# Deformable convolution with attention: the image is projected by all nine tap matrices ahead of the sampling

### What is the reference?

```python
# layer 0
offset = conv2d(gn(x), offset_w) + offset_b              # 18 numbers for each pixel
p  = p0 + pn + offset                                    # 9 places for each pixel
q  = floor(p)                                            # corners, clipped to the 58 x 58 padded image
g_lt = (1 - (py - qlt_y)) * trunc(1 - (px - qlt_x))      # two corners only where px is whole,
g_rb = (1 - (qrb_y - py)) * trunc(1 - (qrb_x - px))      # the other two
g_lb = (1 - (py - qlt_y)) * (1 - (qrb_x - px))           # elsewhere
g_rt = (1 - (qrb_y - py)) * (1 - (px - qlt_x))
x_off = g_lt * x[lt] + g_rb * x[rb] + g_lb * x[lb] + g_rt * x[rt]
x = x + conv2d(x_off (9 samples a pixel), conv_w, stride 3)
# layer 1
t = tokens(x)
t = t + softmax(causal(q k^T) * 128**-0.5) v             # of layernorm(t)
t = t + experts(layernorm(t))
```

### Which lines change?

The normalised image is now multiplied by all nine matrices before it is sampled. Two image rows (116 padded pixels) make one of 28 row tiles: three matmuls of 116 x 128 by 128 x 384 fill three banks, ScalarE evicts them, and six DMAs store the 116 x 9 rows of 512 B, each of them twice, in a table of nine planes in DRAM. A plane is laid out by diagonals, so that one gather of 1 KB still brings the two pixels of a sample. Image 0's row tiles are all done before the first step; those of image b+1 are spread over steps 5 to 21 of image b, one tile in steps 7 to 12 and two in the others. The samples are scaled and completed as before, but then VectorE sums the nine of them by one reduce and adds the tokens. The transposes, their evictions, the products and the shift matmul are gone; gather buffers come free when the sum is done. Their bank joins the ring of banks (four for three). The exponential moves from the beginning of a step to the end of the one before; the image's load goes to SyncE's queue and from step 12 to 22; the index work is spread over steps 12 to 17 (from 15 to 17).

```diff
+ROW_TILES = H // 2
+ROW_COLS = 2 * WP
+ROW_STEPS = [s for s in range(5, 22) for _ in range(1 if 7 <= s <= 12 else 2)]
...
+    tap_table = [nc.dram_tensor(f"tap_table{r}", (TAPS * PLANE + 1, C), F32, kind="Internal").ap() for r in range(2)]
...
+            def store_rows(k, n):
+
+                at = ROW_TILES * k + n
+                after(rows_ev, PIECES * (at + 1))
+                for j in range(2):
+                    y = 1 + 2 * n + j
+                    for d, x0, x1 in ((y, 0, WP - y), (0, WP - y, WP), (HP, 0, WP)):
+                        sp.dma_start(planes[k % 2][:, d:d + x1 - x0, y, :].rearrange("t d c -> d t c"),
+                                     rows_out[at % 2][j * WP + x0:j * WP + x1, :, :])\
+                          .then_inc(rows_stored[at % 2], 16)
...
-                after(table_in[b % 2], 64 * (b // 2 + 1))
-
-                after(smp_tp, PIECES * (t - RING + 1))
+                for r in range(2):
+                    after(rows_stored[r], 96 * (ROW_TILES // 2) * (b + 1))
+
+                after(t1_done, t - RING + 1)
                 for n in range(TAPS):
                     pool.indirect_dma_start(
-                        g[t % RING][:, n, :], None, pair_table[b % 2],
+                        g[t % RING][:, n, :], None, tap_table[b % 2],
...
-            def keep_samples(t, p):
-                b = t // TILES
-                after(smp_tp, PIECES * t + p + 1)
-                act.activation(smp_t[p][:], ring_bank(("smp", t, p))[:, 0:(3 if p < PIECES - 1 else 4) * P], ACT.Copy,
-                               scale=rs[:, b % 2:b % 2 + 1]).then_inc(smp_ev, 1)
+            def keep_rows(k, n):
+
+                at = ROW_TILES * k + n
+                after(rows_stored[at % 2], 96 * (at // 2))
+                for p in range(PIECES):
+                    after(rows_mm, PIECES * at + p + 1)
+                    act.activation(rows_out[at % 2][:, 3 * p:3 * p + 3, :],
+                                   ring_bank(("rows", k, n, p))[0:ROW_COLS, 0:3 * P]
+                                   .rearrange("x (t c) -> x t c", t=3), ACT.Copy).then_inc(rows_ev, 1)
...
+                if step < ALL:
+
+                    k, row = GPI * b + s // PER, t1[:, t1_slot(step), :]
+                    after(sampled, PIECES * (step + 1))
+                    link(dve.tensor_reduce(red[:], g[step % RING][:, :, 0:C].rearrange("p n c -> p c n"), AXX, ALU.add))
+                    after(xt_in[k % T1_GROUPS], 16 * (k // T1_GROUPS + 1))
+                    dve.tensor_tensor(row, red[:], row, ALU.add).then_inc(t1_done, 1)
...
+            def project_rows(k, n):
+
+                after(normalised, k + 1)
+                at = (1 + 2 * n) * WP
+                for p in range(PIECES):
+                    free_ring(("rows", k, n, p))
+                    pe.matmul(ring_bank(("rows", k, n, p))[0:ROW_COLS, 0:3 * P], xpad[:, at:at + ROW_COLS],
+                              convw_t[:, 3 * p:3 * p + 3, :].rearrange("c t o -> c (t o)"), start=True, stop=True)\
+                      .then_inc(rows_mm, 1)
...
-                if step < ALL:
-                    for p in range(PIECES):
-                        turn_samples(p)
                 for c in range(min(chunks_in(ts), 3)):
                     scores(c)
...
-                if step < ALL:
-                    products(0)
-                    products(1)
+                rows = row_tiles(step)
+                if rows:
+                    project_rows(*rows[0])
...
+                for k, n in rows[1:]:
+                    project_rows(k, n)
```

More of the change, by code:

```diff
@@ L36 @@
 TURN = 2 * OFF_W // P
-ROWS = 2 * HP * WP
+DIAGS = 2 * HP
+PLANE = DIAGS * HP
 RING = 5
 PIECES = 3
+ROW_TILES = H // 2
+ROW_COLS = 2 * WP
+ROW_STEPS = [s for s in range(5, 22) for _ in range(1 if 7 <= s <= 12 else 2)]
 SLOTS = 32
@@ L79 @@
 LMAX, LEXP, LTOP, LREPLACE, LCHOSEN, POOLED_OUT = 8, 9, 9, 10, 11, 15
-INDEX = 15
-TABLE_STEP, LOAD_STEP = 1, 12
+INDEX = (12, 13, 14, 16, 17)
+LOAD_STEP = 22
 def misc_at(step, place):
@@ L90, in misc_order @@
 def misc_order():
-    order = [("gstat", 0, 0), ("shift", 0, 0)]
+    order = [("gstat", 0, 0)]
     for c in range(OFF_CHUNKS):
@@ L98, in misc_order @@
         for place in "EFML":
-            order += [u for u in misc_at(step, place) if u[0] not in ("gstat", "shift", "chunk", "turn") or u[1] > 0]
+            order += [u for u in misc_at(step, place) if u[0] not in ("gstat", "chunk", "turn") or u[1] > 0]
     return order
@@ L130, with row_tiles @@
     CHUNKS_BEFORE.append(CHUNKS_BEFORE[-1] + chunks_in(_t))
+def row_tiles(step):
+    b, s = divmod(step, TILES)
+    return [(b + 1, n) for n, at in enumerate(ROW_STEPS) if at == s and b + 1 < B]
 def ring_order():
-    order = []
+    order = [("rows", 0, n, p) for n in range(ROW_TILES) for p in range(PIECES)]
     for step in range(END):
-        if step < ALL:
-            order += [("smp", step, p) for p in range(PIECES)]
-        order += [("prob", step - LAG_V, c) for c in range(chunks_in(step - LAG_V))]
+        rows, v = row_tiles(step), step - LAG_V
+        order += [("rows", *rows[0], p) for p in range(PIECES) if rows]
+        order += [("prob", v, c) for c in range(chunks_in(v))]
+        order += [("rows", *k, p) for k in rows[1:] for p in range(PIECES)]
     return order
@@ L246, in first_part @@
         gstat = sb("gstat", [P, 4])
[L247 to L250, removed]
+        nb = sb("nb", [P, 1])
+        rs = sb("rs", [P, 1])
         wa = sb("wa", [P, 2, TILES * TAPS])
         wb = sb("wb", [P, 2, TILES * TAPS])
-        u = sb("u", [P, 2, (TILES - 1) * TAPS + P])
         idx = sb("idx", [P, 2, TILES * TAPS], U32)
         g = [sb(f"g{r}", [P, TAPS, 2 * C]) for r in range(RING)]
-        smp_t = [sb(f"smp_t{p}", [P, (3 if p < PIECES - 1 else 4) * P]) for p in range(PIECES)]
+        rows_out = [sb(f"rows_out{r}", [ROW_COLS, TAPS, C]) for r in range(2)]
+        red = sb("red", [P, C])
         t1 = sb("t1", [P, T1_GROUPS * PER, C])
@@ L283, in first_part @@
         pm_tok = middle[:, 0:TILES * E].rearrange("p (t e) -> p t e", e=E)
-        qf, qi, tmp, fx1, eq, om = (
-            middle[:, a * TILES * TAPS:z * TILES * TAPS].rearrange("p (t k) -> p t k", t=TILES)
-            for a, z in ((0, 2), (2, 4), (4, 6), (6, 7), (7, 8), (8, 9)))
+        qf, qi, tmp, fx1, eq, om, a = (
+            middle[:, TILES * (E + a * TAPS):TILES * (E + z * TAPS)].rearrange("p (t k) -> p t k", t=TILES)
+            for a, z in ((0, 2), (2, 4), (4, 6), (2, 3), (3, 4), (4, 5), (5, 6)))
         qi = qi.bitcast(I32)
@@ L289, in first_part @@
         raw_conv = prob[:, NP + TAPS * C:NP + 2 * TAPS * C]
-        zero = prob[0:HP, 0:C]
+        zero = prob[:, 0:C]
+        tap_base = sel[:, 18:18 + TAPS]
+        planes = [t[0:TAPS * PLANE].rearrange("(t d y) c -> t d y c", t=TAPS, d=DIAGS) for t in tap_table]
         bank_s = [psum(f"bank_s{r}") for r in range(2)]
-        bank_r = [psum(f"bank_r{r}") for r in range(3)]
-        bank_o, bank_conv, bank_misc = psum("bank_o"), psum("bank_conv"), psum("bank_misc")
-        conv_ps, attn_ps = bank_conv[:, 0:P], bank_o[:, 0:P]
+        bank_r = [psum(f"bank_r{r}") for r in range(4)]
+        bank_o, bank_misc = psum("bank_o"), psum("bank_misc")
+        attn_ps = bank_o[:, 0:P]
         weights_in, zeroed, border_in = sem("weights_in"), sem("zeroed"), sem("border_in")
@@ L299, in first_part @@
         x_in = sem("x_in")
-        table_in = [sem(f"table_in{r}") for r in range(2)]
+        rows_stored = [sem(f"rows_stored{r}") for r in range(2)]
         gathered = [sem(f"gathered{r}") for r in range(RING)]
@@ L330, in ring_bank @@
         def ring_bank(use):
-            return bank_r[RING_AT[use] % 3]
+            return bank_r[RING_AT[use] % 4]
         def key_chunk(b, k0, w):
@@ L342, in _, with load_image @@
             after = Waits(sp)
+            def load_image(k):
+                sp.dma_start(xpad[:].rearrange("p (y x) -> p y x", x=WP)[:, 1:1 + H, 1:1 + W],
+                             x_cm[k].rearrange("c (y x) -> c y x", x=W)).then_inc(x_in, 16)
+            def store_rows(k, n):
[7 more added lines that the diff above has]
+                          .then_inc(rows_stored[at % 2], 16)
+            after(zeroed, 1)
+            load_image(0)
             for dst, src in ((ident[:], c_ident), (mask[:], c_mask), (group[:], c_group), (sel[:], c_sel),
@@ L353, in _ @@
                 sp.dma_start(dst, src).then_inc(weights_in, 16)
[L355 to L364, removed]
+            after(zeroed, 6)
+            for r in range(2):
+                for y in (0, HP - 1):
+                    sp.dma_start(planes[r][:, :, y, :].rearrange("t d c -> d t c"),
+                                 zero[0:DIAGS, :].unsqueeze(1).broadcast_to([DIAGS, TAPS, C])).then_inc(border_in, 16)
+                sp.dma_start(tap_table[r][TAPS * PLANE:], zero[0:1, :]).then_inc(border_in, 16)
             def load_tokens(k):
@@ L382, in _ @@
                 load_tokens(k)
```

(160 more changed lines are left out.)

43 lines of the change are left out of this document (12 added, 31 removed), and 2 rows, old and new, of the table MISC.

### What does the profiler show before the change?

How to read it: one execution, slowest core, us unless ns; L and a number is a source line. 1 busy time by engine, 2 the same in 40 slices (tenths; PEclk the granted TensorE clock), 3 DMA queues, 4 the chain that set the end, 5 groups by cost and what they waited for, 6 DMA issues and landing times. The chain is left out here.

```text
span 4449.2 us, 53569 instructions
## 1 busy us (share of the span) xinstructions
PE 3343.4 (75%) x19490; PEld 2474.5 (56%) x19490; DVE 1875.9 (42%) x7086; ACT 1841.2 (41%) x4004; POOL 1737.7 (39%) x1815
## 2 busy tenths in 40 slices
PE   3267777778777778778777778778777887689469
PEld 1245656556556556556556656556555666567233
DVE  1234443554444444554444444554445444444211
ACT  1234444444444444444444444445444455454100
POOL 1655433544344433544344433544344434520000
PEclk8578889889888889889888888889888898889665
DMA  5423231422323232322323232422323212310565
GB/s 128 148 81 92 72 108 59 100 70 62 113 72 92 70 114 62 98 70 64 113 73 92 71 114 62 97 75 63 113 77 77 72 59 72 87 42 6 205 215 192
DMA packets 261586, 406.03 MB, mean 91 GB/s; under 512 B 43033, under 2 KB 174265, under 8 KB 258251
## 3 DMA queue, kind: packets, MB, share of 16 engines
q0 software_dynamic: 86400, 236.04, 18.3%
q1 hardware_dynamic: 68859, 101.82, 7.3%
q10 hardware_dynamic: 106064, 64.75, 5.4%
HBM read 368.52 MB, written 85.35 MB: 102 GB/s over the span
## 5 line engine op out<-in xcount | busy, mean ns | idle before, releaser
L428 POOL DMA_INDIRECT g<-pair_table,idx x1800 | 1725.5, 959 | 2216.5 <-PE bank_r L937 1600.7
L981 PE MATMUL bank_o<-vals,prob_t 128*128 128x128 f32 x5200 | 834.1, 312 | 499.0 <-ACT prob_t L478 276.8
L981 PEld LDWEIGHTS bank_o<-vals,prob_t 128*128 128x128 f32 x5200 | 739.8, 220 | 578.1 <-ACT prob_t L478 315.4
L478 ACT ACTIVATE prob_t<-bank_r 128x512 f32<-128x512 f32 (+3 forms) x728 | 395.7, 548 | 1241.1 <-PE bank_r L968 682.3
L700 DVE CUSTOM_DVE_ANT_0 prob<-bank_s,mask 128x512 f32<-128x512 f32 (+3 forms) x728 | 454.7, 632 | 784.0 <-PE bank_s L959 568.6
L959 PE MATMUL bank_s<-keys,qt 128*128 128x512 f32 (+3 forms) x1456 | 712.8, 597 | 18.0 <-DVE cmax L700 13.0
L945 PE MATMUL bank_conv<-convw_t,smp_t 128*128 128x128 f32 x3600 | 516.9, 293 | 195.2 <-ACT smp_t L471 156.5
L945 PEld LDWEIGHTS bank_conv<-convw_t,smp_t 128*128 128x128 f32 x3600 | 474.9, 206 | 269.0 <-ACT smp_t L471 190.8
L465 ACT ACTIVATE g<-g,wa 128x128 f32<-128x128 f32 x1800 | 564.2, 390 | 32.3 <-DMA g<-pair_table,idx 32.3
L690 DVE SCALAR_TENSOR_TENSOR g<-g,wb 128x128 f32<-128x128 f32 x1800 | 500.6, 346 | 104.4 <-ACT g L465 100.0
L785 DVE TENSOR_TENSOR t<-bank_conv,t 128x128 f32<-128x128 f32 x200 | 58.2, 291 | 997.4 <-remote 677.5
(11 more groups left out here) (151 smaller groups left out, 2540.9 us busy)
## 6 DMA issues: line engine op xcount, KB each, us to landing
pair_table<-in_dram ACTq DMA_DIRECT2D x32, 1568.0 KB
g<-pair_table,idx POOLq DMA_INDIRECT x1800
w1s<-in_dram SPq DMA_DIRECT2D x16, 1024.0 KB, 6.0
w2s<-in_dram SPq DMA_DIRECT2D x16, 1024.0 KB, 8.6
t2s<-t_dram SPq DMA_DIRECT2D x8, 1600.0 KB, 13.2
xpad<-in_dram ACTq DMA_DIRECT2D x8, 1568.0 KB
out_dram<-res SPq DMA_DIRECT2D x8, 1568.0 KB, 6.2
t<-in_dram SPq DMA_DIRECT2D x48, 256.0 KB
```

What stands on the lines that cost most here:

```text
L428: pool.indirect_dma_start(g[t % RING][:, n, :], None, pair_table[b % 2], bass.IndirectOffsetOnAxis(ap=idx[:, b % 2, i * TAPS + n:i * TAPS ...
L478: act.activation(prob_t[q % 2][:, 0:w], ring_bank(("prob", t, c))[:, 0:w], ACT.Copy)\
L981: last = pe.matmul(attn_ps, prob_t[q % 2][:, n * P:(n + 1) * P], vals[:, slot(tb, at), :], start=(at == 0), stop=(at == ti))
```

### How long did it take before?

| | before |
|---|---|
| time, median of 3 runs | 4438.28 us (4437.64 to 4453.51) |
| profiled execution: its own time / its span | 4451.03 / 4449.2 us |
| TensorE busy | 3343.4 us (75%) |
| VectorE busy | 1875.9 us (42%) |
| ScalarE busy | 1841.2 us (41%) |
| GpSimd busy | 1737.7 us (39%) |
| mean granted TensorE clock | 0.849 |
| DMA moved | 406.03 MB, mean 91 GB/s |

### Faster or slower?

Slower: a run takes 57.2% more time than it did.

The change makes the kernel much slower: 6986.55 us (median of 8 runs, 6973.03 to 6999.48) against 4441.65 us, ratio 1.572, 95% interval 1.570 to 1.574.

A forecast was written before the change was run, and what follows sets the result against it. The prediction took TensorE's list plus its waits for ScalarE or VectorE to bound a step. From 4438 us it took 300 of work and 230 of waits, added 110 for the beginning and 20 for store waits: about 4040 us, range 3800 to 4420.

The forecast's parts named there:

- the rate of the stores: Image 0's table before the first gather: 28 tiles of 1.07 MB at some 200 GB/s, 150 us.
- 20 us for waits in the steady state: Later images' stores add 30 MB an image; DMA has room, with some ScalarE waits for a store, charged 20 us.
- 110 us for the beginning: Image 0's table must be written before the first gather: 150 us of stores, of which 110 us are charged.
- The named way to slower: 512 B row stores drain at half rate, ScalarE waits every row tile, next gathers late: about 4650 us; chance of slower 0.23.
- 300 us were expected: TensorE's list: transposes, products and shift work removed, projections added; saves nearly 40 us an image, some 300 us in all.
- Both terms of the forecast: TensorE's work per image: about 97 us removed over 25 steps, 59 us added by 84 projections.
- The 230 us of waits: TensorE's waits ahead of products and transposes, 195.2 and 93.7 us, go away; most of that, 230 us, is gained.
- VectorE's reduce fits in its idle time: VectorE in the steps: the added reduce fits in its idle time; no cost charged.

### Why was the prediction wrong?

The forecast was 4040 us, faster, with a range of 3800 to 4420 us. It came out at 6987 us, slower by 57%.

**The main cause is how the stores of the projected rows are dealt to the DMA engines.** Each store has as its slowest dimension a run of pixels of image row y: 58, y or 58 - y of them. By the count that the times of single row tiles bear out (25 of them, 23.0 to 24.2 ns a row on the busiest engine), runs of 47 or 53 pixels went to one engine and runs of 58 to two. So of some 58000 rows of 512 B an image the busiest engine carried 24156, at 23.6 ns each: 570 us an image. With nothing changed but a cut of those runs into a multiple of 16 and a rest, the same bytes in 1.6 times as many stores, the kernel took 4583 us where before took 4510 on that chip, ratio 1.015 for 1.572. With only the runs of 58 pixels cut, a third of all, it took 5086 us (one run). ScalarE's waits for stores fell from 3195 to 129 us with the cut.

**The step that failed is the rate of the stores.** The prediction took some 200 GB/s for them and charged 20 us for waits in the steady state and 110 us for the beginning. It names no row for the 200 GB/s, and no run shows these stores at it: they moved 50 GB/s, and 174 GB/s with the runs cut. What it names is a stretch of the kernel before with another pattern, gathers and table copies, at 164 GB/s with a DMA share of 0.53, and it read the idle share as room. But a share is a mean over 16 engines: in the stores of the beginning it was 0.17, under three engines at work on average, while ScalarE stood waiting for them. The first gather came at 625 us, not near 210, which is 522 us later than before; and from the first gather to the end the kernel took some 2010 us longer, where the forecast had a gain and 20 us of waits.

**The named way to slower was the right one in kind.** It said that the stores drain at half the rate, that ScalarE stands in every row tile for a store two tiles back, that the next gathers start late, and it gave 4650 us. That is what happened, at a quarter of the rate and not half, so its 4650 us were far too few.

**The rest of the miss is the gain that did not come.** With well-dealt stores the forecast would still have missed: ratio 1.015, where 4040 of 4438 us is 0.910.
- TensorE's work fell, by somewhat less than forecast: 300 us were expected, and its busy time went from 3343 us before to 3097 us with the cut stores, 246 us, at a mean granted clock of 0.813 where before had 0.847 on that chip. Both terms of the forecast were low: it removed 776 us and added 472 us, where the removed groups had been busy 918 us and the projections took 550 us with the cut stores. Under the change itself it rose to 3384 us, at a mean granted clock of 0.696 against 0.849; the engine stood more between its matmuls.
- The 230 us of waits did not come back. The waits ahead of the products and the transposes are gone, but TensorE now waits ahead of the scores for VectorE (187 us, 13 before) and longer for ScalarE's evictions of the probabilities (427 us, 277 before). Its idle time did not fall; span less busy time is 1106 us before and 1485 us with the cut stores (traced on another chip, on which before is 1.6% slower), about 128 us of the difference the later first gather (231 us for 103).
- "VectorE's reduce fits in its idle time" was wrong. The sum took 2.14 us a step, and with cut stores and the sum over two taps of nine (0.42 us) the time fell by about 124 us: some third of the 343 us taken from VectorE was on the path.
- The stores still cost in the steady state. With the cut stores of six images left out the time fell by about 146 us, 24 us for each. GpSimd's wait of some 35 us for the last of them at an image's beginning is a part of it; how much is not shown, since SyncE's issues and the traffic left with the stores. ScalarE's wait is no part: 129 us with the stores of six images and 125 us without. The prediction had charged 20 us in all.
- With both taken away, the stores of six images and seven of the nine taps in the sum, the kernel took 4269 us of 4441, ratio 0.960. What keeps it from 0.910 is the 230 us of waits. In that kernel TensorE was busy 319 us less than before, close to the 300 forecast, but idle 142 us more (1248 for 1106), 128 us of it the later first gather, of which 110 us were charged. By this count the idle time of the steps did not shrink at all. Which waits took the place of those that went, and how much of them is the order of the lists, no run parted further.

How much of the 57 points belongs to the dealing, 56 of them, is shown by the run that changes the cut of the runs alone. Why light row tiles, with only the runs of 58 pixels cut, take 5.6 us where their rows would need about 4 was not tried; SyncE's issuing of their eight stores is a candidate, since with all runs cut it issued 198 stores in 127.39 us without a wait, 0.64 us each.

### What carries over to other kernels?

Before a store is priced by bytes, look at the size of its slowest dimension. Here counts without a large divisor up to 16 put it on one DMA engine (47, 53) or two (58) of 16, and cutting them into a multiple of 16 and a small rest brought the kernel from 1.572 to 1.015 of the time before, at the price of 1.6 times as many stores to issue. A low DMA share (0.17) beside a long wait for DMA (3195 us) was no room but the sign of this; equal transfers that took unequal times (14.6 and 27.6 us for the same bytes) told it apart from a slow queue or memory. And work that is moved off the leading engine goes into the in-order lists of the others, where it can delay what the leading engine waits for next: VectorE's sum did, with VectorE 50% busy.

### What did the runs show of the hardware?

- A 512 B row from SBUF to DRAM cost 23.6 ns on the busiest DMA engine, by the count of its rows, to within 3% over tiles of 603 to 1170 rows. With the rows spread evenly it cost more: 174 GB/s at a share of 0.8 is 16 x 0.8 engines / (174 GB/s / 512 B) = 38 ns for each row, where the same working gives 28 ns for the change itself (50 GB/s at 0.17). The 30 MB took about 170 us and not the 103 us worked out from 23.6 ns; whether the rows or SyncE's issuing (0.64 us a store, without a wait) set that is not shown.
- VectorE's reduce over a strided inner dimension was slow: 2140 ns for 1152 elements a partition with 1 KB between successive ones, and 424 ns for 256, so 1.9 and 1.7 ns an element, where the reduce of 3136 contiguous elements took 3378 ns, 1.1 ns an element. Whether the stride causes it was not tried apart; the first also makes 128 sums a partition and the last a single maximum. The Trainium skill, page "SBUF — State Buffer", section "Door 1: The DMA port swizzle", says that SBUF has lines of 16 bytes and each access that crosses to a new line pays a penalty; the two reduces agree with it in direction.

The two reduces, from the kernel after (duration ns min/median/max; first and last start; form):

```profile
L810 DVE TENSOR_REDUCE red<-g x200: 2083/2140/2195, 641.5 to 6555.2; 128x128 f32<-128x1152 f32 x100
```

```profile
L838 DVE TENSOR_REDUCE lmax<-logit x8: 3376/3378/3410, 1618.5 to 6655.9; 64x1 f32<-64x3136 f32 x8
```
